# Linear attention in one of eight cores' programs: denominators ahead of the second product, and sums moved to TensorE

## The diff under test

- The denominators are made ahead of the second product: key sums on VectorE (`ksum`), their product with the queries on GpSimd (`dprod`), the sum, the small addend and the reciprocal on VectorE (`den`), and the queries divided by them on GpSimd (`qn`). The row of ones goes, so products have 1024 numbers per row in place of 1152.
- The sums over key dimensions leave VectorE: for each tile eight f32 matmuls of the product against the identity accumulate in PSUM, which adds and turns at once (`attT`, now by tile, into the bank `hT`).
- The sums over heads of tiles 1 and 3 leave VectorE: sixteen f32 matmuls of 64 columns with the identity as weights accumulate in the banks `gate` and `up`, from which `mult2` reads them.
- GpSimd keeps one first product per batch (t = 2); VectorE has the other fourteen products.
- The steps `hidden`, `scales_x` and `round_x` are split into single instructions, and the four orders are new.

```diff
-GATE_UP_BANKS = (("gateup",), (0, 1))
+GATE_UP_BANKS = (("gate", "up"), (0, 1))
+PE_SUMS = (1, 3)
 XB, HB, MCH = NT * D // QB, FF // QB, MLP // P
-Q_LAG = 2
...
 STAGE2_POOL = """
     q_scale:1 divide_x:1 divide_h:0.0 scale_x:1 divide_h:0.1-2 scale_h:0.0 divide_h:0.3 scale_h:0.1-2 divide_h:1.0
-    scale_h:0.3 scale_h:1.0 divide_h:1.1-2 l_scale:0.0 scale_h:1.1 divide_h:1.3 scale_h:1.2-3 l_scale:0.1
-    l_scale:1.0 features:0.0-1 l_scale:1.1 features:0.2 mult1:0.1 features:0.3 mult1:0.3 mult2:0.1 mult2:0.3
-    features:1.0-1 den:0 features:1.2 divide:0 mult1:1.1 features:1.3 mult1:1.3 l_scale:0.2 mult2:1.1 mult2:1.3
-    x_plus:0 den:1 divide:1 l_scale:1.2 q_scale:2 divide_x:2 x_plus:1 scale_x:2 q_scale:3 divide_x:3 divide_h:2.0-1
-    scale_x:3 scale_h:2.0 divide_h:2.2-3 scale_h:2.1-2 divide_h:3.0 scale_h:2.3 divide_h:3.1-2 scale_h:3.0-1
-    divide_h:3.3 scale_h:3.2-3
+    scale_h:0.3 scale_h:1.0 divide_h:1.1-2 l_scale:0.0 scale_h:1.1 divide_h:1.3 l_scale:0.1 scale_h:1.2-3
+    features:0.0-3 mult1:0.2 l_scale:1.0-1 dprod:0 qn:0 features:1.0-3 dprod:1 mult1:1.2 qn:1 x_plus:0 l_scale:0.2
+    l_scale:1.2 x_plus:1 q_scale:2 divide_x:2 scale_x:2 q_scale:3 divide_x:3 divide_h:2.0-1 scale_x:3 scale_h:2.0
+    divide_h:2.2-3 scale_h:2.1-2 divide_h:3.0 scale_h:2.3 divide_h:3.1-2 scale_h:3.0-1 divide_h:3.3 scale_h:3.2-3
 """
 STAGE2_ACT = """
-    silu:0.0-2 magic:0.0 silu:0.3 magic:0.1 q_xT:1 magic:0.2 hT:0.0 silu:1.0 hT:0.1 magic:0.3 silu:1.1 hT:0.2
-    silu:1.2 magic:1.0 hT:0.3 silu:1.3 magic:1.1-2 hT:1.0 magic:1.3 hT:1.1-3 z:0 zT:0 project:0.0-3 z:1 zT:1
-    project:1.0-3 attT:0 z2:0 z2T:0 gelu:0.0-1 attT:1 gelu:0.2-3 z2:1 z2T:1 gelu:1.0-3 q_xT:2 silu:2.0-2 magic:2.0
+    silu:0.0-2 magic:0.0 silu:0.3 magic:0.1 q_xT:1 magic:0.2 hT:0.0 silu:1.0 hT:0.1 magic:0.3 silu:1.1 hT:0.2 silu:1.2
+    magic:1.0 hT:0.3 silu:1.3 magic:1.1-2 hT:1.0 z:0 magic:1.3 hT:1.1 zT:0 hT:1.2 project:0.0-3 hT:1.3 z:1 zT:1
+    project:1.0-3 attT:0.0 z2:0 z2T:0 gelu:0.0-1 attT:1.0 gelu:0.2-3 z2:1 z2T:1 gelu:1.0-3 q_xT:2 silu:2.0-2 magic:2.0
     silu:2.3 magic:2.1 q_xT:3 magic:2.2 silu:3.0 hT:2.0-1 magic:2.3 silu:3.1-2 magic:3.0 silu:3.3 hT:2.2 magic:3.1
     hT:2.3 magic:3.2 hT:3.0-1 magic:3.3 hT:3.2-3
 """
...
 STAGE2_DVE = """
...
-    l_apply:1 z_stats:1 mult1:0.0 sum1:0.0 mult1:0.2 mult2:0.0 sum1:0.1 shift:1.1 sum2:0.0 sum1:0.2-3 mult2:0.2
-    sum2:0.1-3 mult1:1.0 invert:0 sum1:1.0 mult1:1.2 mult2:1.0 sum1:1.2 x1:0 sum1:1.1 shift:0.2 mult2:1.2 sum1:1.3
-    sum2:1.2 sum2:1.1 sum2:1.0 sum2:1.3 invert:1 x1:1 shift:1.2 l_x:0 q_stats:2 q_apply:2 scales_x:2 round_x:2 l_x:1
...
+    h_max:1.3 h_shift:1.1 l_apply:0 h_over:1.3 h_round:1.1 z_stats:0 h_inv:1.3 h_exponent:1.2 h_shift:1.2 shift:0.1
+    h_round:1.2 h_exponent:1.3 h_shift:1.3 h_round:1.3 mult1:0.0-1 q_x:1 l_stats:1 sum1:0.2 mult1:0.3 l_apply:1
+    z_stats:1 sum1:0.0 shift:1.1 ksum:0 den:0.0-2 mult2:0.1-2 mult2:0.0 mult2:0.3 mult1:1.1 ksum:1 mult1:1.0 sum1:1.0
+    den:1.0-2 mult1:1.3 sum1:1.2 mult2:1.2 x1:0 mult2:1.1 x1_stats:0 mult2:1.0 mult2:1.3 shift:0.2 x1:1 x1_stats:1
+    shift:1.2 l_x:0 q_stats:2 q_apply:2 scales_x:2.0-2 round_x:2.0-3 l_x:1 q_stats:3 h:2.0 h_max:2.0 h_over:2.0
...
 STAGE2_PE = """
     gateup:0.0-2 q_xT:1 gateup:0.3 hT:0.0 gateup:1.0 down:0.0 hT:0.1-2 gateup:1.1-2 hT:0.3 down:0.1-3 gateup:1.3
-    hT:1.0-1 down:1.0 hT:1.2 down:1.1 hT:1.3 down:1.2-3 zT:0 qkv:0.0-3 zT:1 qkv:1.0-3 attT:0 wo:0 z2T:0 fc:0.0-3
-    attT:1 wo:1 proj:0.0-3 z2T:1 fc:1.0-2 proj:1.0 fc:1.3 proj:1.1-3 q_xT:2 gateup:2.0-3 q_xT:3 hT:2.0 gateup:3.0
-    hT:2.1 gateup:3.1 down:2.0 hT:2.2 gateup:3.2-3 down:2.1 hT:2.3 hT:3.0 down:2.2-3 hT:3.1 down:3.0 hT:3.2 down:3.1
-    hT:3.3 down:3.2-3
+    hT:1.0-1 down:1.0 zT:0 hT:1.2 qkv:0.0-2 down:1.1 qkv:0.3 hT:1.3 down:1.2-3 sum1:0.1 sum1:0.3 zT:1 qkv:1.0-3
+    attT:0.1 attT:0.0 attT:0.3 attT:0.2 sum1:1.1 wo:0 sum1:1.3 attT:1.1 attT:1.0 z2T:0 attT:1.3 fc:0.0-1 attT:1.2
+    fc:0.2-3 wo:1 proj:0.0-3 z2T:1 fc:1.0-3 proj:1.0-3 q_xT:2 gateup:2.0-3 q_xT:3 hT:2.0 gateup:3.0 hT:2.1 gateup:3.1
+    down:2.0 hT:2.2 gateup:3.2-3 down:2.1 hT:2.3 hT:3.0 down:2.2-3 hT:3.1 down:3.0 hT:3.2 down:3.1 hT:3.3 down:3.2-3
 """
...
+        kv = [sb(f"kv{i}", [P, DH, DH]) for i in range(NT)]
+        for name, t in zip(("gate", "up"), PE_SUMS):
+            kv[t] = {"gate": ps_gate, "up": ps_up}[name][:, 0:DH * DH].rearrange("p (e d) -> p e d", d=DH)
+        ksum, dprod, qn = ([sb(f"{name}{i}", shape) for i in range(NB)] for name, shape in (
+            ("ksum", [P, NT, DH]), ("dprod", [P, NT * H, DH]), ("qn", [P, NT * H, DH])))
+        den, dene, rden = ([sb(f"{name}{i}", [P, NT * H]) for i in range(NB)] for name in ("den", "dene", "rden"))
...
-            shape = [P, EW, DH, H]
-            eng.tensor_tensor(prod[t][:, :].rearrange("p (e d h) -> p e d h", e=EW, d=DH),
-                              f[n][:, t, 1, :, :].rearrange("p o (d h) -> p o d h", d=DH).broadcast_to(shape),
-                              va[n][:, t, :, :, :].broadcast_to(shape), ALU.mult).then_inc(mult1_done[t], 1)
+                eng.wait_ge(attT_pe[t], n)
+            keys = f[n][:, t, 1, 0, :].rearrange("p (d h) -> p d h", d=DH)
+            if t in PE_SUMS:
+                shape = [P, H, DH, DH]
+                eng.tensor_tensor(prod[t][:, :].rearrange("p (h e d) -> p h e d", h=H, e=DH),
+                                  keys.rearrange("p d h -> p h d").unsqueeze(2).broadcast_to(shape),
+                                  va[n][:, t, :, :].rearrange("p e h -> p h e").unsqueeze(3).broadcast_to(shape),
+                                  ALU.mult).then_inc(mult1_done[t], 1)
+            else:
+                shape = [P, DH, DH, H]
+                eng.tensor_tensor(prod[t][:, :].rearrange("p (e d h) -> p e d h", e=DH, d=DH),
+                                  keys.unsqueeze(1).broadcast_to(shape),
+                                  va[n][:, t, :, :].unsqueeze(2).broadcast_to(shape),
+                                  ALU.mult).then_inc(mult1_done[t], 1)
 
         def multiply2(eng, n, t):
 
             eng.wait_ge(kv_done[t], n + 1)
-            shape = [P, H, EW, DH]
-            eng.tensor_tensor(prod[t][:, :].rearrange("p (h e d) -> p h e d", h=H, e=EW),
-                              f[n][:, t, 0, :, :].rearrange("p o (h d) -> p h o d", d=DH).broadcast_to(shape),
-                              kv[t][:, :, :, :].broadcast_to(shape), ALU.mult).then_inc(mult2_done[t], 1)
+            eng.wait_ge(qn_done, n + 1)
+            shape = [P, DH, H, DH]
+            eng.tensor_tensor(prod[t][:, :].rearrange("p (d h e) -> p d h e", d=DH, h=H),
+                              qn[n][:, t * H:(t + 1) * H, :].rearrange("p h d -> p d h").unsqueeze(3).broadcast_to(shape),
+                              kv[t][:, :, :].rearrange("p e d -> p d e").unsqueeze(2).broadcast_to(shape),
+                              ALU.mult).then_inc(mult2_done[t], 1)
...
-            def denominators(n):
-                for t in range(NT):
-                    pool.wait_ge(out_done[t], n + 1)
-                if n >= 1:
-                    pool.wait_ge(rden_done, n)
-                pool.tensor_scalar(den[:, :, 0], sums[:, :, :, DH].rearrange("p t h -> p (t h)"), EPS_DEN, None,
-                                   ALU.add).then_inc(den_done, 1)
-
-            def divide(n):
+            def denominator_products(n):
+                pool.wait_ge(ksum_done, n + 1)
+                shape = [P, NT, H, DH]
+                pool.tensor_tensor(dprod[n][:, :, :].rearrange("p (t h) d -> p t h d", t=NT),
+                                   f[n][:, :, 0, 0, :].rearrange("p t (h d) -> p t h d", d=DH),
+                                   ksum[n][:, :, :].unsqueeze(2).broadcast_to(shape), ALU.mult).then_inc(dprod_done, 1)
+
+            def normalise_queries(n):
                 pool.wait_ge(rden_done, n + 1)
-                if n >= 1:
-                    pool.wait_ge(attT_pe, n)
-                pool.tensor_tensor(att[:, :].rearrange("p (a d) -> p a d", d=DH),
-                                   sums[:, :, :, 0:DH].rearrange("p t h d -> p (t h) d"),
-                                   rden[:, :, :].broadcast_to([P, NT * H, DH]), ALU.mult).then_inc(att_done, 1)
+                pool.tensor_tensor(qn[n][:, :, :].rearrange("p (t h) d -> p t h d", t=NT),
+                                   f[n][:, :, 0, 0, :].rearrange("p t (h d) -> p t h d", d=DH),
+                                   rden[n][:, :].rearrange("p (t h) -> p t h", t=NT).unsqueeze(3).broadcast_to(
+                                       [P, NT, H, DH]), ALU.mult).then_inc(qn_done, 1)
...
+                for t in range(NT):
+                    act.wait_ge(attT_pe[t], n + 1)
                 if n >= 1:
                     act.wait_ge(wo_pe, n)
-                act.activation(attT[:, :], ps_turn[:, :], ACT.Copy).then_inc(attT_done, 1)
+                act.activation(attT[:, :], ps_hT[:, :], ACT.Copy).then_inc(attT_done, 1)
...
             def sum1(n, t):
...
```

(129 more changed lines are left out.)

115 lines of the change are left out of this document (57 added, 58 removed).

## What the kernel has to compute

```python
def _L1_attn_ref(q_x, ...):
    xn = _ln(q_x, ln1_w, ln1_b)
    q = (xn @ wq + bq).reshape(b, n, H, HD).transpose(0, 2, 1, 3)
    k = (xn @ wk + bk).reshape(b, n, H, HD).transpose(0, 2, 1, 3)
    v = (xn @ wv + bv).reshape(b, n, H, HD).transpose(0, 2, 1, 3)
    fq = jax.nn.elu(q) + 1.0
    fk = jax.nn.elu(k) + 1.0
    kv = jnp.einsum('bhnd,bhne->bnde', fk, v)
    qkv = jnp.einsum('bhnd,bnde->bhne', fq, kv)
    k_sum = fk.sum(axis=1)
    qk = jnp.einsum('bhnd,bnd->bhn', fq, k_sum)
    attn = qkv / (qk[..., None] + 1e-06)
    attn = attn.transpose(0, 2, 1, 3).reshape(b, n, c)
    attn = attn @ wo + bo
    x = q_x + attn
    h = _ln(x, ln2_w, ln2_b)
    h = jax.nn.gelu(h @ fc_w + fc_b, approximate=False)
    return x + (h @ proj_w + proj_b)
```

## Where the time went without the edit

| | |
|---|---|
| time before, median of 3 | 522.46 us (517.81 to 527.12) |
| profiled execution: its time, span of its slowest core | 517.91 us, 515.9 us |
| spans of the eight cores | 510.1 to 515.9 us |
| mean granted TensorE clock of the cores | 0.857 to 0.873 of full speed |
| busy: TensorE (PE), weight loads (PEld) | 369.7 us (72%), 162.9 us (32%) |
| busy: VectorE (DVE) | 413.8 us (80%) |
| busy: ScalarE (ACT) | 310.3 us (60%) |
| busy: GpSimd (POOL) | 176.0 us (34%) |

### Profiler output for the unedited kernel

The page is one execution under the profiler, slowest core; times in us unless marked ns, Lnnn a source line. Parts: engine busy times, 40 slices in busy tenths (PEclk is TensorE's granted clock), DMA queues, the critical chain, the costliest instruction groups (busy, mean ns, idle before and its releaser), DMA issues. The chain is left out here.

```text
span 515.9 us, 6805 instructions; the slowest of 8 cores (510.1 to 515.9 us)
## 1 busy us (share of the span) xinstructions
PE 369.7 (72%) x2023; PEld 162.9 (32%) x2023; DVE 413.8 (80%) x928; ACT 310.3 (60%) x797; POOL 176.0 (34%) x244
## 2 busy tenths in 40 slices
PE   2337878858898989898978888853684518478475
PEld 1123212312144444443322131122264303255245
DVE  4988899988898829963898998966988699936974
ACT  1107999897839670688989989961242613334242
POOL 7812000112014440343012020013446489923553
PEclk9757999969899998999989998995576856599778
DMA  4364600001620145026202620000200000000001
GB/s 109 91 135 125 163 15 1 2 0 59 127 61 3 34 100 115 2 65 122 64 0 64 139 46 0 2 1 15 46 2 0 1 0 0 0 2 1 1 0 41
DMA packets 16141, 22.60 MB, mean 44 GB/s; under 512 B 3271, under 2 KB 13386, under 8 KB 15242
## 3 DMA queue, kind: packets, MB, share of 16 engines
q1 hardware_dynamic: 16106, 22.19, 18.5%
HBM read 16.74 MB, written 5.24 MB: 43 GB/s over the span
## 5 line engine op out<-in xcount | busy, mean ns | idle before, releaser
L604 ACT ACTIVATE exps<-ring,f_negmax 128x512 f32<-128x512 f32 x256 | 172.8, 774 | 16.6 <-DVE f_negmax L793 15.3
L793 DVE TENSOR_REDUCE f_negmax<-ring 128x1 f32<-128x512 f32 x256 | 157.0, 675 | 19.7 <-PE ring L989 19.5
L989 PE MATMUL ring<-qs,ks 125*128 125x512 bf16 x256 | 84.4, 395 | 30.7 <-ACT exps L604 27.1
L604 ACT ACTIVATION_READ_ACCUMULATOR exps<-ring,f_negmax 128x1 f32 x256 | 75.2, 294 | 0.0
L1000 PE MATMUL f_av<-exps,f_vs 128*32 128x512 f32 x512 | 70.0, 645 | 5.8 <-POOL f_vs L525 5.7
L525 POOL TENSOR_TENSOR f_vs<-f_v,f_inv 128x64 f32<-128x64 f32 x32 | 9.4, 294 | 144.4 <-DVE f_inv L800 144.4
L989 PEld LDWEIGHTS ring<-qs,ks 125*128 125x128 bf16 x256 | 21.8, 97 | 109.7 <-ACT exps L604 94.6
L879 DVE TENSOR_REDUCE a_mx<-ring 128x1 f32<-128x384 f32 (+3 forms) x88 | 50.0, 630 | 7.1 <-PE ring L1018 6.9
L1016 PE MATMUL ring<-ks,qs 125*128 125x128 bf16 (+3 forms) x128 | 29.7, 313 | 3.2 <-DMA qs<-scratch_q 1.7
L1637 ACT ACTIVATE s_hm<-s_hm,s_minus_magic 128x352 f32<-128x352 f32 x16 | 9.4, 587 | 27.5 <-DVE s_hm L1767 27.5
L1944 PE MATMUL s_hT<-ident,s_hq 128*128 128x128 f32 (+1 forms) x48 | 11.1, 355 | 16.4 <-ACT s_hqT L1646 8.7
(11 more groups left out here) (248 smaller groups left out, 756.8 us busy)
## 6 DMA issues: line engine op xcount, KB each, us to landing
ks<-scratch_k SPq DMA_DIRECT2D x36, 96.0 KB
qs<-scratch_q SPq DMA_DIRECT2D x12, 288.0 KB
ks<-scratch_k SPq DMA_DIRECT2D x18, 192.0 KB
qs<-scratch_q SPq DMA_DIRECT2D x6, 576.0 KB
scratch_q<-parts_q SPq DMA_DIRECT2D x6, 384.0 KB, 3.1
scratch_k<-parts_k SPq DMA_DIRECT2D x18, 128.0 KB
x<-in_L_attn_x SPq DMA_DIRECT2D x2, 256.0 KB, 3.9
out<-x SPq DMA_DIRECT2D x2, 256.0 KB, 2.3
```

Source lines behind the costliest of these rows:

```text
L604: act.activation(pt[q % NBUF][:, j, i * SEQ:(i + 1) * SEQ], bank("f_scores", n, r), ACT.Exp, bias=f_negmax[:, r % 16:r % 16 + 1], accum_ou ...
L793: dve.tensor_reduce(f_negmax[:, r % 16:r % 16 + 1], bank("f_scores", n, r), AX.X, ALU.max, negate=True).then_inc(f_max_done, 1)
L989: pe.matmul(dst, ks[b][0:MROW, h, kb * P:(kb + 1) * P], qs[b][0:MROW, h, :], start=True, stop=True).then_inc(f_sc_pe, 1)
```

## Timing with the edit

Run time went up by 1.3%.

| | before | after |
|---|---|---|
| time, median of 20 executions of each | 518.55 us | 526.28 us |
| ratio after/before, 95% interval | | 1.0126 [1.0101, 1.0152] |
| profiled execution: time, span of its slowest core | 517.91 us, 515.9 us | 523.28 us, 521.2 us |
| mean granted TensorE clock of the cores | 0.857 to 0.873 | 0.892 to 0.905 |
| busy: TensorE, VectorE, GpSimd | 369.7, 413.8, 176.0 us | 393.5, 405.7, 160.6 us |

The change makes the kernel 1.3% slower, some 6.5 us. VectorE's busy time fell by 8 us over the whole span and TensorE's rose by 24. Neither says what the end does; for that, look at the stretch of the linear attention.

The account below looks back on a forecast made before the run. The prediction took VectorE to pace the attention stretch before the change and TensorE to limit it after; 5 us gained against 4.5 us lost came to about nothing, so 523 us, range 511 to 536.

Parts of the forecast that it names:

- 32 us of work: VectorE between about 409 and 451 us: some 32 us of work after the change in place of 42.
- VectorE paces the stretch (42 us): Between about 409 and 451 us VectorE sets the pace, busy in 13.6 and 12.9 of 14 us.
- 16 us of sums leave VectorE: All eight sums after the second product and four of eight after the first leave VectorE: 12 times 1.34 us.
- Six more products at about 1.2 us each, and the ones contended by GpSimd 4 us shorter, 3 us net: VectorE takes six multiplications from GpSimd, 7 us; its multiplications beside GpSimd's shrink by 4 us.
- Key sums and denominators 3 us: Key sums and denominators add about 3 us to VectorE's work.
- Two waits for GpSimd's part in them: Denominators, now ahead of the second product, hold VectorE some 2.5 us in the first batch.
- the 10 us that VectorE was to gain: VectorE's net saving in the stretch from about 409 to 451 us: 10 us.
- TensorE gets 128 matmuls at 0.24 us and comes to 40 us: 64 f32 matmuls of the turn cost 15 us, 64 head sums 8 to 15; TensorE totals some 40 us.
- TensorE becomes the limiter and leaves 2 of VectorE's 10 us: TensorE, with some 40 us in order, limits the stretch; 2 us of VectorE's 10 us gain remain.
- The turn's last tile (TensorE's last sum of batch 0) ahead of the output projection, 2 us: On TensorE the turn's last tile stands directly ahead of the output projection and costs 2 us.
- Earlier start, 3 us back: The earlier normalisation of batch 0 gives 3 us back.
- The strongest other side, 509 us if TensorE keeps its full clock and its sums overlap with VectorE's work: Denser TensorE work keeps full clock, head sums overlap, VectorE's 10 us come through: 509 us; chance 0.16 faster by over 2%.

## Review

### Why the prediction was close in time and wrong about VectorE

**The main cause.** The change was to relieve VectorE, and VectorE wasn't relieved. From the first feature (GpSimd's first step on batch 0's queries and keys, with which the attention starts) to VectorE's last product or sum, VectorE had 40.0 us of work in a stretch of 42.9 before, and 41.2 us in 48.1 after; the forecast was 32 us of work. What sets the end is batch 0's output addition, where VectorE adds the attention to its input; from there to the end it was 76.2 us before and 76.7 after. That addition came 41.8 us after the first feature in place of 31.7. Of these 10.1 us, 1.1 are more work, 4.0 are more waits (new are 2.6 us for GpSimd's part in the denominators and 2.4 us for TensorE's sums, while some of the earlier ones are gone), and 5.0 are its later place among VectorE's steps. An earlier start gave 5.4 us back, and the kernel took 526.3 us against 518.6. On five of the eight cores no wait for TensorE's new sums stood in VectorE's way, and the addition was still 8.5 us later than before. Cuts bear this out: with TensorE's new matmuls cut to one per group and the steps in an earlier order the kernel took 1.004 of the time before, and cutting VectorE's eight products of tiles 1 and 3 as well brought it to 0.993 and the addition to 31.6 us after the first feature.

The steps of the forecast, one by one:

- **VectorE paces the stretch (42 us): right.** It was busy 40.0 of 42.9 us before.
- **16 us of sums leave VectorE: right in size.** They went from 21.1 to 4.9 us. But 7.9 us of those taken off stood behind batch 0's output addition and could not bring it forward; the forecast counted all 16.
- **Six more products at about 1.2 us each, and the ones contended by GpSimd 4 us shorter, 3 us net: mis-sized.** All products together went from 16.1 us (eight) to 23.8 us (fourteen), 7.7 more. The estimate took its price from a product whose operands were read in order. Six of the fourteen cost that, 1.2 us. Eight cost 1.8 to 2.55 us: the layout that lets TensorE sum makes VectorE read an SBUF operand with a step of 8 or 16 numbers. The same product with the same step took 1.21 us from PSUM, and those from SBUF took 2.0 us with GpSimd idle too. That SBUF and not PSUM is the operand's place matters is shown; that the step is the cause goes with it in every run, but no kernel read that operand in order by itself. At 1.2 us each the eight would have taken 6.7 us less, an estimate from these rows.
- **Key sums and denominators 3 us: half of what they took.** They went from 0.6 to 6.3 us of VectorE's work. One step of 64 numbers took 2.26 us beside a product of GpSimd, and 0.19 us without. Two waits for GpSimd's part in them cost 2.6 us more in the first batch, as forecast (2.5 us).
- **A term that was missing.** Steps of batch 1's normalisation, which before ran ahead of the first feature, moved into the stretch, some 4 us. They are the other side of the earlier start. The sum is then -16.2 + 7.7 + 5.8 + 4 = +1.3 us, against +1.1 measured, in place of the 10 us that VectorE was to gain.
- **TensorE gets 128 matmuls at 0.24 us and comes to 40 us: right, with the clock as it was.** It was busy 41.8 of the 48.1 us. At the granted clock 1.00 a matmul took 0.23 us, also in the head sums of half the width (3.68 to 3.79 us for 16); one group of 16 took 5.72 us at 0.63, so all 128 took 32 us. The granted clock rose from 0.66 to 0.88 in the 55 us around, with 1.00 from 431 us on.
- **TensorE becomes the limiter and leaves 2 of VectorE's 10 us: not so.** It was a second limit and not the first: with its new matmuls cut the kernel stayed at 1.013 in the order of the change, and came from 1.026 to 1.004 in the order that puts batch 0's output addition earlier. One limit is lifted at a time, and the other one holds: with the denominators left out VectorE had 6 us less to do and waited 10.7 us for TensorE, whose sums of batch 0 stand behind batch 1's projections; with the matmuls cut as well it waited 6.7 us for those projections.
- **Work taken off TensorE came back in the clock.** With seven eighths of its sums over key dimensions left out TensorE was busy 48.7 us in place of 48.1 in the same 55 us, with a third fewer instructions, at a granted clock of 0.59 in place of 0.88, and the kernel was at 1.021. On cores of both dies that clock was 0.58 to 0.69.
- **The turn's last tile (TensorE's last sum of batch 0) ahead of the output projection, 2 us: not seen.** The projection was done at 442 us, and the addition that takes it started at 444.5 without a wait: it stood in VectorE's order behind batch 1's products.
- **Earlier start, 3 us back: right in kind, 5.4 us.**
- **The strongest other side, 509 us if TensorE keeps its full clock and its sums overlap with VectorE's work:** the overlap came, the clock in part (1.00 from 431 us on, 0.59 from 419 to 431). The 10 us didn't come through because VectorE had not saved them.

That 523 us was near the measured 526 is luck. The sum set a gain of 5 against a loss of 4.5; measured were a start 5.4 us earlier and an addition 10.1 us later after it. It also stood on a time before of 522.5 us, the median of three, where twenty executions gave 518.6: forecast was about no change, and measured were 1.3%. What stays open is how much of the 10 us each part carries alone. Taken away one after the other, the matmuls gave 1.2 us, the order 3.2 and the products 5.8, but another sequence gives other shares: in the early order the matmuls gave 5.2 us. A layout in which all operands are read in order wasn't tried.

### What to carry to other kernels

Price an operation by a row with the same access pattern and operand place, not by its number of elements: the layout that pleases the receiving engine is paid by the one that makes it. When work moves to an engine that lay idle in the same chain, ask whether the engine that gives it really gets shorter, all small steps and moved steps included, and take both limits away together in an experiment, since each hides the other. Ask too where the saved work stands: what lies behind the step that the end waits for brings nothing, here 7.9 of 16 us. Work taken off TensorE can come back as a lower clock, so a cut there need not show what the work cost.

### What the runs showed of the hardware that had not been expected

- In the changed kernel VectorE's f32 product of 1024 numbers per row took 1.20 to 1.23 us with operands in order or the stepped operand in PSUM, and 1.8 to 2.55 us with an operand in SBUF read with a step of 8 or 16 numbers (1.88 to 2.02 us where GpSimd stood idle). The Trainium skill ("SBUF — State Buffer", box on cachelines in "Door 1: The DMA port swizzle") says that SBUF lines hold 16 bytes, that f32 can be stepped by 4 for free, and that each access to a new line costs; the SBUF rows agree in direction.
- A VectorE step of 64 numbers took 2.26 us and ended 0.05 us after a GpSimd product that had started 0.15 us ahead of it (436.64 to 439.00 us); alone it took 0.19 us. The Trainium skill ("SBUF — State Buffer", "SBUF: two separate sides") says that VectorE and GpSimd share a pair of ports as an exclusive lock, held for the whole instruction; these two rows agree.
- At the granted clock 1.00 an f32 matmul of 64 columns took 0.23 us, as one of 128 columns did; TensorE's weight loads were busy almost all of the time (13.25 of 14.00 us in the stretch from 431 to 445 us, which holds both kinds).
